# Loading nine block diagonal weight matrices as packed blocks, and a new fixed order of work

## What was changed

Nine matrices of 128x128 that are zero outside four blocks of 32x32 (keys, values, four of queries, two of the feed-forward part and the centring matrix) leave the packed weights. Their blocks arrive side by side, 128x288 in all, in a transfer of their own, in a region of `heads_out` that is not used until later. GpSimd clears the full matrices at the start, and ScalarE copies the blocks into place with one operation for each head. Users of the matrices wait for that. The load rate of the scheduler goes from 3.5 to 3.25 us per megabyte, the rank tables are all replaced, and with them the order of work on the engines.

```diff
 for _name, _n in (("gnn_w", 2 * H), ("gnn_w3", H), ("gnn_w3_rows", H), ("gnn_bias", H),
-                  ("hl", P), ("k", P), ("v", P), ("q", NE * P), ("gate", NE * NH * NE), ("gate_0", NE * NH * NE), ("gate_1", NE * NH * NE), ("fc1", P), ("fc2", P),
-                  ("centre", P), ("centre_g", P), ("gate_cg", NH * NH), ("fgate", NH), ("gate_b", NH * NE), ("fnorm_b", D), ("hl_b", 1), ("ln_g_col", 1),
+                  ("hl", P), ("gate", NE * NH * NE), ("gate_0", NE * NH * NE), ("gate_1", NE * NH * NE),
+                  ("centre_g", P), ("gate_cg", NH * NH), ("fgate", NH), ("gate_b", NH * NE), ("fnorm_b", D), ("hl_b", 1), ("ln_g_col", 1),
                   ("ln_b_col", 1), ("fnorm_g_col", 1), ("fnorm_b_col", 1), ("fc1_b", 1), ("fc2_b", 1)):
     PACK[_name] = (sum(n for _, n in PACK.values()), _n)
 PACK_W = sum(n for _, n in PACK.values())
 PACK_FIRST = PACK["hl"][0]
+BY_HEAD = ("k", "v", "q", "fc1", "fc2", "centre")
+BY_HEAD_AT = dict(zip(BY_HEAD, (0, 1, 2, NE + 2, NE + 3, NE + 4)))
+N_BY_HEAD = NE + 5
...
+    "expand": (-131.89, 1, 1, 1), "warm": (239.42, -244.59, -241.62, 671.15),
+    "key_ones": (-304.76, 69.11, -187.37, -680.53), "masks": (105.58, 1, 1, 1),
...
-MB = 3.5
+MB = 3.25
...
-    add(("rest_w",), "SP", 0.75 * MB, [("acc", 0, 2)], rank=0.6)
+    add(("rest_w",), "SP", 0.52 * MB, [("acc", 0, 2)], rank=0.6)
...
+    add(("expand",), "ACT", 1.9, [("rest_w",)])
...
-        add(("keys", g), "PE", (4 * GW, 0.05), [("sxT", g)], claim="ANY")
-        add(("queries", g), "PE", (2 * GW, 0.45), [("sxT", g)], claim="ANY")
+        add(("keys", g), "PE", (4 * GW, 0.05), [("sxT", g), ("expand",)], claim="ANY")
+        add(("queries", g), "PE", (2 * GW, 0.45), [("sxT", g), ("expand",)], claim="ANY")
...
-        add(("values", g), "PE", (4 * GW, 0.05), [("sxT", g)], claim="ANY")
+        add(("values", g), "PE", (4 * GW, 0.05), [("sxT", g), ("expand",)], claim="ANY")
...
-    add(("centre_g",), "POOL", 0.85, [("rest_w",)], shared=True)
+    add(("centre_g",), "POOL", 0.85, [("expand",)], shared=True)
     add(("gate_g",), "ACT", 0.25, [("rest_w",)])
-    add(("gate_c",), "PE", (4 * NH * NH, 0.3), [("gate_g",)], claim="ANY")
+    add(("gate_c",), "PE", (4 * NH * NH, 0.3), [("gate_g",), ("expand",)], claim="ANY")
...
         pack = sb("pack", [P, PACK_W])
         w = {name: pack[:, s0:s0 + n] for name, (s0, n) in PACK.items()}
+        whole = sb("whole", [P, N_BY_HEAD, P])
+        for name, at in BY_HEAD_AT.items():
+            w[name] = whole[:, at:at + (NE if name == "q" else 1), :].rearrange("p x c -> p (x c)")
...
+        def compact():
+
+            return heads_out[:, 0].rearrange("p e q -> p (e q)")[:, 0:N_BY_HEAD * D].rearrange("p (x d) -> p x d", d=D)
...
                     sp.dma_start(pack[:, PACK_FIRST:PACK_W], a["weights"][:, PACK_FIRST:PACK_W]).then_inc(rest_w_in, 16)
+                    sp.dma_start(compact(), a["weights_by_head"]).then_inc(by_head_in, 16)
                     sp.dma_start(masks[:], a["token_masks"]).then_inc(masks_in, 16)
...
             pool.tensor_tensor(fold[:], ident[:, 0:P // 2], ident[:, P // 2:P], ALU.add).then_inc(consts, 1)
+            pool.memset(whole[:], 0.0).then_inc(consts, 1)
             for name in ORDER["POOL"]:
                 kind = name[0]
                 if kind == "centre_g":
                     pool.wait_ge(rest_w_in, 16)
+                    pool.wait_ge(s["expand"], 1)
                     pool.tensor_tensor(centre_fold[:], w["centre"][:, 0:P // 2], w["centre"][:, P // 2:P], ALU.add)
                     pool.tensor_tensor(w["centre_g"], w["centre_g"], w["centre"], ALU.mult).then_inc(s["centre_g"], 1)
                 elif kind == "bias":
...
+                elif kind == "expand":
+                    act.wait_ge(consts, 4)
+                    act.wait_ge(by_head_in, 16)
+                    for h in range(NH):
+                        rows = slice(D * h, D * h + D)
+                        last = act.activation(whole[rows, :, rows], compact()[rows], ACT.Copy)
+                    last.then_inc(s["expand"], 1)
...
                     bank = claim(name)
                     pe.wait_ge(s["sxT"], nth("sxT", g))
+                    pe.wait_ge(s["expand"], 1)
                     pe.matmul(bank[:], w["k"], sxT[:], start=True, stop=True).then_inc(s["keys"], 1)
                 elif kind == "queries":
                     g = name[1]
                     bank = claim(name)
                     pe.wait_ge(s["sxT"], nth("sxT", g))
+                    pe.wait_ge(s["expand"], 1)
...
-        "k": block_diagonal(i["L0_ffn_wk"].transpose(0, 2, 1)),
-        "v": block_diagonal(i["L0_ffn_wv"].transpose(0, 2, 1)),
-        "q": np.concatenate([block_diagonal(i["L0_ffn_wq"][:, e].transpose(0, 2, 1)) for e in range(NE)], axis=1),
         "gate": gate, "gate_0": np.tile(gate[0:P // 2], (2, 1)), "gate_1": np.tile(gate[P // 2:P], (2, 1)),
...
-        "fc1": block_diagonal(np.repeat(i["L0_ffn_fc1_w"].T[None], NH, axis=0)),
-        "fc2": block_diagonal(np.repeat(i["L0_ffn_fc2_w"].T[None], NH, axis=0)),
...
+def weights_by_head(i):
+
+    def same(x):
+        return np.repeat(x[None], NH, axis=0)
+
+    parts = [i["L0_ffn_wk"].transpose(0, 2, 1), i["L0_ffn_wv"].transpose(0, 2, 1)]
+    parts += [i["L0_ffn_wq"][:, e].transpose(0, 2, 1) for e in range(NE)]
+    parts += [same(i["L0_ffn_fc1_w"].T), same(i["L0_ffn_fc2_w"].T), same((np.eye(D) - 1.0 / D).astype(np.float32))]
+    return np.ascontiguousarray(np.stack([p.reshape(P, D) for p in parts], axis=1).astype(np.float32))
```

More of the change, by code:

```diff
@@ L186 @@
 RANKS = {
[L187 to L192, removed]
@@ L193 @@
-    "edge_sum": (-140.75, -239.03, 211.62, 162.03), "nbr": (64.93, -34.13, -72.31, -309.77),
-    "base": (-124.32, -113.42, -747.44, 366.19), "edge_w": (-218.96, 52.06, -224.75, -82.29),
[4 rows of a table removed]
[L199 to L214, removed]
@@ L215 @@
-    "mix_turn": (116.16, 130.13, 230.98, 93.91), "gate_shift": (-212.37, 86.19, -216.52, 45.15),
-    "gate_exp": (-26.91, -26.57, -288.56, -88.44), "shared": (-125.98, 402.98, -39.84, -130.94),
[3 rows of a table removed]
-    "fxT": (139.98, 16.14, 6.59, 18.73), "nonzero": (169.28, -198.45, -284.99, -404.77),
[4 rows of a table removed]
-    "out_exp": (-167.35, -236.52, -71.46, -258.18), "result": (153.21, -404.06, -39.92, -262.16),
-    "store": (-625.76, 113.2, 40.56, -132.27), "turn_over": (4130.35, 224.34, -54.33, 231.85),
-    "resid": (-90.59, -149.07, -40.01, 881.29), "fc_m": (-82.19, -145.25, -144.36, -177.97),
@@ new lines @@
+    "key_ones": (-304.76, 69.11, -187.37, -680.53), "masks": (105.58, 1, 1, 1),
+    "stats1": (170.39, 23.58, 386.35, 95.37), "rstd": (124.54, -382.75, 51.77, 95.97),
+    "refine": (-46.02, -216.2, 1685.78, -715.22), "xn": (52.88, -609.06, -356.96, 291.24),
+    "xn_b": (-463.08, 43.12, -74.24, -229.95), "bias": (86.63, -223.42, 33.42, 77.83),
+    "turn": (-270.06, -159.43, -334.71, -8.59), "xnT": (-459.95, -137.17, 114.14, 52.83),
+    "zero": (-116.68, 18.6, -143.85, 116.33), "cols": (-132.22, 73.14, -204.14, -76.33),
@@ new lines @@
+    "edge_sum": (-15.19, 127.23, 1267.16, -333.99), "nbr": (-109.66, -216.94, 603.03, 37.75),
+    "base": (-248.19, 338.44, 229.59, 114.72), "edge_w": (-177.71, -206.01, 183.92, 45.25),
[4 rows of a table added]
+    "features": (-404.28, 375.52, 124.95, 91.94), "sxT": (1694.2, 95.39, -39.23, -172.28),
+    "keys": (-466.95, 221.89, -41.71, -95.14), "queries": (162.88, -90.73, 44.86, 299.74),
+    "hi_k": (-304.81, -19.99, -479.56, 1044.04), "lo_k": (50.64, -39.88, 388.06, -350.56),
+    "hi_q": (278.42, -214.85, 42.01, -37.51), "lo_q": (456.66, 160.44, 293.96, 113.04),
@@ new lines @@
+    "values": (-202.22, -346.12, 1151.74, 442.13), "v": (290.47, 308.91, 226.84, 468.2),
+    "own": (-327.25, 233.38, 400.77, -239.77), "own_back": (-84.69, 239.95, 128.55, 69.18),
+    "acc": (-14.66, 262.48, 1625.37, 986.46), "edge": (94.02, 117.8, -117.25, 144.21),
+    "col_sum": (1693.83, 184.21, 609.38, 7.26), "chunk": (-186.37, -265.8, 100.84, 200.25),
+    "cmax": (117.92, 126.66, 723.02, -287.98), "row_max": (389.02, 122.86, -474.04, 201.97),
+    "turn_max": (76.3, -101.1, -150.3, -25.16), "max_rows": (-140.31, -44.21, -394.77, 448.41),
@@ new lines @@
+    "scores": (299.83, 375.63, -39.17, -745.58), "exp": (724.31, -193.67, -9.18, 135.07),
+    "pv": (48.87, 549.49, -311.54, -408.5), "add_pair": (155.05, 258.38, -356.35, -29.39),
+    "add_quad": (-24.88, -120.22, 92.02, 32.56), "pair_v": (-494.18, -52.25, -241.1, 380.81),
+    "quad_v": (286.45, 322.72, -9.28, 200.81), "sums": (92.53, 200.81, -114.31, -210.12),
+    "row_sums": (51.04, 34.64, 457.77, 352.62), "early": (44.42, 147.28, 151.58, -217.94),
+    "sum_turn": (-37.39, 273.88, -12.53, -333.26), "logits": (-9.34, 740.09, 35.02, -106.24),
@@ new lines @@
+    "mix_turn": (116.16, 743.86, 230.98, 1145.03), "gate_shift": (-212.37, 216.31, -216.52, -15.78),
```

(30 more changed lines are left out.)

## What the kernel has to compute

```python
# x (2048, 128), adj (2048, 2048); N = 2048, NH = NE = 4, D = 32
n = layernorm(x)
support = concat(n, adj @ n, einsum('ij,ji->i', adj, adj)[:, None])
x = x + support @ gnn_weight + gnn_bias
y = layernorm(x)[None]                              # b = 1
sx = einsum('bsh,ndh->bnsd', y, hl_w) + hl_b        # four heads of 32
q = einsum('bnsd,neod->bneso', sx, wq)              # four experts per head
k = einsum('bnsd,nod->bnso', sx, wk)
v = einsum('bnsd,nod->bnso', sx, wv)
att = softmax(einsum('bnesd,bntd->bnest', q, k) * D ** 0.5 + causal)
qkv = einsum('bnest,bntd->bnesd', att, v)           # 0 where sx == 0
gs = softmax(einsum('bnsf,nef->bnse', out, gate_w) + gate_b)
hn = layernorm(sum_e(qkv * gs) + resid) * ln_g + ln_b
hx = relu(fx @ fc1_w.T + fc1_b) @ fc2_w.T + fc2_b   # fx is hn by heads; masked where fx == 0
fout = layernorm(hx + fx) * fnorm_g + fnorm_b
x = x + fout * softmax(fout @ fgate_w.T)            # one factor per head
```

## The kernel as it stood

| what | before |
|---|---|
| time, median of three | 217.23 us |
| profiled execution | 217.76 us, span of its slowest core 216.0 us |
| spans of the eight cores | 212.4 to 216.0 us |
| PE busy | 202.2 us, 94% |
| DVE, ACT, POOL busy | 154.5, 111.8, 41.6 us |
| read from HBM | 28.19 MB |
| the large weight transfer | 837.5 KB, 18.8 us from issue to landing |
| the masks behind it | 136.0 KB |
| TensorE filler matmuls (L1310) | 13.5 us on one bank's line of the page |

### Profiler output for the unedited kernel

How to read it: one execution, slowest core, us unless ns; L and a number is a source line. 1 busy time by engine, 2 the same in 40 slices (tenths; PEclk the granted TensorE clock), 3 DMA queues, 4 the chain that set the end, 5 groups by cost and what they waited for, 6 DMA issues and landing times.

```text
span 216.0 us, 4045 instructions; the slowest of 8 cores (212.4 to 216.0 us)
## 1 busy us (share of the span) xinstructions
PE 202.2 (94%) x1355; PEld 118.8 (55%) x1355; DVE 154.5 (72%) x441; ACT 111.8 (52%) x235; POOL 41.6 (19%) x41
## 2 busy tenths in 40 slices
PE   5899899989999999999999999999999999999970
PEld 2344344544436545576554686757577776676440
DVE  2369974465767883579877888798768786996734
ACT  8931121251791437943159846699474779442111
POOL 3005330010000000200000306651497830000000
PEclk9999999999999999999999999999699999999996
DMA  5999999999999926994000000000000000000000
GB/s 112 275 311 313 321 344 321 289 310 327 325 333 326 324 92 155 299 306 160 3 0 2 0 6 15 5 0 0 3 0 3 2 3 0 3 3 15 0 0 12
DMA packets 10564, 28.72 MB, mean 133 GB/s; under 512 B 1200, under 2 KB 2096, under 8 KB 10544
## 3 DMA queue, kind: packets, MB, share of 16 engines
q1 hardware_dynamic: 10544, 28.46, 42.0%
HBM read 28.19 MB, written 0.26 MB: 132 GB/s over the span
## 4 chain that ended last, share of the span: by engine, by line
PE 67%; SPq 12%; DMA 9%; DVE 6%; ACT 3%; issue 2%; DVEq 0%; ACTq 0%
PE bank_A L1342 18%; DMA blocks<-adj_turned 9%; SPq L836 6%; PE bank_O L1455 5%; PE bank_S L1421 4%; SPq L826 4%; PE bank_A L1442 3%; PE bank_E L1442 3%; PE bank_O L1471 3%; PE bank_E L1356 2%; PE bank_S L1442 2%; PE bank_A L1421 2%; PE bank_M L1421 2%; DVE probs L803 2%; PE bank_M L1455 1%
## 5 line engine op out<-in xcount | busy, mean ns | idle before, releaser
L1342 PE MATMUL bank_A<-blocks,xn 128*128 128x512 f32 x128 | 61.5, 602 | 2.4 <-DMA blocks<-adj_turned 1.7
L1342 PEld LDWEIGHTS bank_A<-blocks,xn 128*128 128x128 f32 x128 | 22.6, 189 | 24.8 <-issue 20.2
L803 POOL TENSOR_TENSOR probs<-probs 128x768 f32<-128x768 f32 (+3 forms) x12 | 18.5, 1549 | 86.4 <-PE bank_O L1455 85.9
L994 DVE TENSOR_REDUCE chunk_max<-bank_S 128x1 f32<-128x512 f32 (+1 forms) x39 | 24.4, 625 | 9.6 <-PE bank_S L1421 9.3
L1421 PE MATMUL bank_S<-keys,queries 96*128 96x512 f32 (+1 forms) x39 | 19.0, 486 | 0.0
L945 DVE CUSTOM_DVE_ANT_0 strips<-strips,blocks 128x512 f32<-128x512 f32 (+3 forms) x24 | 14.3, 605 | 3.8 <-DMA strips<-adj_rows 3.1
L803 POOL TENSOR_TENSOR blocks<-blocks 128x1024 f32<-128x1024 f32 x6 | 14.2, 2379 | 9.4 <-PE bank_O L1455 8.8
L1310 PE MATMUL bank_S<-ident_bf 128*128 128x512 bf16 x48 | 13.5, 426 | 2.2 <-POOL ident_bf L865 2.2
L1225 ACT ACTIVATE keys<-bank_S 32x512 fp32r<-32x512 f32 x24 | 14.1, 589 | 1.5 <-PE bank_S L1393 1.1
L945 DVE CUSTOM_DVE_ANT_0 probs<-probs,blocks 128x512 f32<-128x512 f32 (+3 forms) x16 | 11.1, 708 | 5.2 <-DMA probs<-adj_rows 5.1
L994 DVE TENSOR_REDUCE chunk_max<-bank_A 128x1 f32<-128x512 f32 (+1 forms) x20 | 12.4, 631 | 2.5 <-PE bank_A L1421 2.4
(11 more groups left out here) (291 smaller groups left out, 416.8 us busy)
## 6 DMA issues: line engine op xcount, KB each, us to landing
blocks<-adj_turned SPq DMA_DIRECT2D x32, 512.0 KB, 14.2
strips<-adj_rows SPq DMA_DIRECT2D x12, 256.0 KB, 14.2
probs<-adj_rows SPq DMA_DIRECT2D x12, 256.0 KB, 14.8
strips<-adj_diagonal SPq DMA_DIRECT2D x3, 640.0 KB, 9.9
x<-x_tokens SPq DMA_DIRECT2D x4, 256.0 KB, 10.5
pack<-weights SPq DMA_DIRECT2D x1, 837.5 KB, 18.8
probs<-adj_diagonal SPq DMA_DIRECT2D x1, 640.0 KB, 16.1
pack<-weights SPq DMA_DIRECT2D x1, 320.0 KB, 11.9
```

What stands on the lines that cost most here:

```text
L803: last = engine.tensor_tensor(total, total, prob_view(other, strip, many), ALU.add)
L994: dve.reduce_max(chunk_max[:, g, 2 * h + half, c:c + 1], bank_of("chunk", i)[:, 0:cols], AX).then_inc(s["cmax"], 1)
L1342: last = pe.matmul(bank[:], xn[:, first + j, :], blocks[:, n % BLOCK_RING, j, :], start=i == 0 and j == 0, stop=i == BLOCKS - 1 and j == B ...
```

## Expected

The prediction took transfers of adjacency blocks to bound the kernel up to 47.8 us, and TensorE's matmuls after that. Its terms summed as 217.2 - 1.4 (loading) - 0.2 (order) = 215.6 us, range 213.4 to 218.2 us.

## On the chip

Run time went up by 1.4%.

The changed kernel took 220.22 us, the median of four executions (218.41 to 224.35); the kernel before took 217.12 us (216.92 to 217.39). The ratio is 1.0136, with a 95% interval of 1.0081 to 1.0191: slower by 1.4%, clear of the noise. Executions over 1.5% above the fastest of the same kernel are left out of the ratios, and under the new order these differ from the others by a halved clock on single cores, so medians over all executions stand beside the ratios. The change also widened the spread from 0.5 to 5.9 us.

A forecast was written before the change was run, and what follows sets the result against it.

The forecast's parts named there:

- 0.44 MB less is loaded: Weight loading: 1,152 columns removed and 288 added, so 0.442 MB less, all ahead of the blocks ending the transfer stage.
- the 1.36 us: Transfer stage, up to 47.8 us: 0.442 MB less at 325 GB/s lets TensorE's own stage begin up to 1.36 us sooner.
- the added work lies beside the chain: Before the first features: four ScalarE copies, estimated 1.8 us, fit in some 5 us; GpSimd's clear falls in its idle start.
- the replanned order gives 0.2 us: All engines: a load rate matching the trace should give fewer or better placed fillers, 0.2 us saved; the largest uncertainty.
- The strongest way to the other side: New order makes TensorE wait for blocks or breaks the kernel's end: about 218.3 us; chance of slower overall 0.21.

## Afterwards

### Why the prediction was wrong

**The outcome and its cause.** I forecast 215.6 us, faster; it is 220.2 against 217.1 us. The packed loading is not at fault. With eight of the nine matrices packed, and the old order of work kept exactly, the kernel took 216.2 us against 216.9 (ratio 0.9964). With the new order alone and everything loaded whole it took 224.3 us (ratio 1.029). The cause is the new fixed order, which costs some 3.9 us: the 3.1 us that are seen and the 0.8 us that the loading gives. It costs in two ways.

One way is TensorE's clock. At 172 to 175 us the order has two sets of eight tiny matmuls, one with 4 and one with 16 columns each, between a few scores. From the second set on the granted clock falls from 2.4 to 1.2 GHz, on some cores for 3.4 us and on some for 13.7 us, and the slowest of eight cores sets the time. The long falls are what costs most: the old order has the short one too, on two cores of the kernel before and on four with the packed loading, and took 217.8 and 215.8 us in those executions. That the clock costs time is shown by added work that saves time. With three of VectorE's tasks moved, which repairs the two waits told below, the median was 221.4 us, and a core was at a mean clock of 0.960 or less in eight of ten executions. With eight filler matmuls of some 1.7 us put around the tiny ones besides, no core was under 0.972 in ten executions, and the median was 218.6 us. The fillers ran on another chip, where the kernel before took the same 216.9 us. That the tiny matmuls and not something else in that stretch bring the fall is argued from where they stand; the runs show only that wide matmuls put there keep the long falls away. The Trainium skill ("TensorE: Matmul & The Clock Gate", "Why this matters for your kernels") warns of idle gaps of TensorE between bursts of matmuls, after which the clock is halved. Here the profile shows TensorE busy for 3.00 of the 3.00 us ahead of the fall, so the measurement differs from that rule: the fall came with no such gap ahead. The ends of matmuls are modelled in a profile, so short gaps between the small ones would not show.

The other way is two waits for VectorE. It stood 3.58 us for a 640 KB strip of the adjacency with TensorE's next input queued behind it, and a 4-element instruction took 1.19 in place of 0.16 us while GpSimd added probabilities; TensorE stood 2.3 and 0.7 us for them on the slowest core (the first from nothing to 2.3 us by core). With the fillers in place, repairing both took the median from 220.2 to 218.6 us, 1.6 us. The Trainium skill's page "SBUF — State Buffer" (section "Who interferes with whom") says that a VectorE instruction with two inputs in SBUF and a GpSimd instruction that reads SBUF exclude each other, and the later one waits. The trace agrees: the short instruction, whose two inputs are both in SBUF, ran from 128.42 to 129.61 us, and GpSimd's add from 128.32 to 129.59 us.

In the changed kernel itself the two ways weigh about the same, by an estimate. Of the 3.9 us, 1.6 us are the waits. Adding 1.7 us of fillers left its median where it was (220.2 us), so the clock had cost about that much, and some 0.6 us stays open. That split rests on four executions of a kernel that ranges over 6 us. Where the waits were repaired, the long falls were the whole loss: the two executions without one took 216.3 and 216.7 us, against 216.9 for the kernel before.

**Point by point.**

- That 0.44 MB less is loaded, and that this helps ahead of the blocks: right. The queue moved 28.02 in place of 28.46 MB, and by 90 us TensorE was four block matmuls ahead, some 1.7 us.
- That the 1.36 us would reach the end: partly. The old order with eight of nine matrices packed (0.39 MB less) gained 0.8 us of the 1.2 us that the transfers allow, with an interval of 0.1 to 1.5. That term was somewhat too large, and is not what made the forecast fail.
- That the added work lies beside the chain: right. The four copies took 1.78 us, with 1.8 estimated, and ended 4.2 us before the first features. GpSimd's clear took no part in any wait that was found.
- That the replanned order gives 0.2 us: this is the step that failed. Its sign was wrong: the order cost some 3.9 us. I took the load rate set nearer to the trace as a reason for a better plan, but a rate is one of the plan's inputs, and the rows I had read said nothing of the second half, where all the tasks had moved too.
- The strongest way to the other side that I named was the new order making TensorE wait for blocks or breaking the end, with 218.3 us. The order was the cause, but not by blocks: TensorE's wait was behind a strip and a stalled vector instruction, and about half of the loss was a clock that I hadn't looked at. The page of the kernel before had the hint, a 6 in the row of the clock in its twenty-ninth slice, behind the same tiny matmuls.

### What to carry to other kernels

When a change replans a fixed order, price the order as a change of its own, and run the old order with the new data movement: here that parted a gain of 0.8 us from a loss. Read the granted clock of every core along the span; where it falls behind tiny matmuls that stand together, putting wide ones between them is worth a try, since on eight cores the unluckiest one sets the time. An engine that works in order should not meet a late transfer, or a stretch of GpSimd adds, ahead of what TensorE needs next.

### What the runs showed of the hardware

- TensorE's clock fell to half with the engine shown fully busy. What preceded it were sixteen matmuls of 4 or 16 columns within 2.9 us (172.14 to 174.99 us). In the kernel before the same sixteen, at 148.80 to 150.90 us, had a fall of 3.4 us behind them on two of eight cores, and with the old order and the packed loading on four of eight.
- A wait can have a fall behind it as well: with the new order and everything loaded whole, TensorE waited 2.58 and 2.34 us on two cores and was at half clock for 3.4 us from about 100 us on. After a wait of 2.27 us in the changed kernel it was not.
- Behind the tiny matmuls the lower clock lasted 3.4 us on most cores that had it and 13.7 us on others, in the same execution: with the two edge products moved, on three cores and on one. Why some cores stay low was not tried, nor was a spreading of the tiny matmuls in place of fillers.
- In the lower clock a pair of scores took 0.80 us against 0.50.
- A VectorE instruction on 4 elements per partition took 1.19 us beside GpSimd's adds, and 0.16 us when it was moved behind two more chunk maxima.
- Half clock in the first 20 us cost nothing that shows: in the profiled execution of the changed kernel six cores were at half clock for 3.4 us there and had done 40 to 43 block matmuls by 45 us, and the two at full clock 42 and 41.
